# Router logits by linearity, the residual norm fused into the add, the shared expert in feature order, and top two by eight-largest and index instructions

## What was changed

- The router's weights are centred once (each expert's mean over the features is taken off). x and the attention's result are each multiplied with them in feature order, and the logits are put together in token order on VectorE with the two norms' factors. The split-precision logits, their bias on ScalarE and the transposes back are gone.
- The attention's norm is one statistic over all 8 tiles. VectorE adds the scaled result to x straight from PSUM; the norm's shift is left out of x1 and comes back in the output's norm. The variance of x1 comes from ScalarE's Square with an accumulated sum.
- The two largest come from `max` and `max_index`, once for each tile.
- The shared expert runs in feature order on 512 tokens at a time, in plain float32, ahead of the routed loop. The loop has 16 pairs in place of 20, and its first two steps have no `down`.

The diff, cut to its core:

```diff
-    SP_PAIRS = NJ // 2
-    PAIRS = SP_PAIRS + TILES // 2
+    PAIRS = TILES // 2
-    WARM_START, WARM_ROUTER, WARM_UP, WARM_TOKENS, WARM_GATHER, WARM_GATHERED = 13, 7, 9, 11, 4, 5
+    WARM_START, WARM_UP, WARM_RANKS, WARM_GATHER, WARM_GATHERED = 13, 9, 5, 4, 5
...
+            def x_transposed(b):
+                pe.wait_ge(a_ready, (b + 1) * C)
+                for j in range(JB):
+                    pe.wait_ge(x_in[2 * b + j // (JB // 2)], 16)
+                    for c in range(C):
+                        last = pe.transpose(bank[XT_BANKS[b][c]][:, j * P:(j + 1) * P],
+                                            x_tok[:, b * JB + j, c * P:(c + 1) * P], ident[:])
+                last.then_inc(xT_psum, 1)
+            def token_logits(dst, src, b):
+                for j in range(b * JB, (b + 1) * JB):
+                    for c in range(C):
+                        last = pe.matmul(dst[:, j * E:(j + 1) * E], src[:, c, j * P:(j + 1) * P], wr_centred[:, c, :],
+                                         start=c == 0, stop=c == C - 1)
+                last.then_inc(logits_psum, 1)
             att_transposed(0, 0)
+            x_transposed(0)
             att_transposed(1, 2)
+            x_transposed(1)
+            pe.wait_ge(xT_ready, C)
+            token_logits(att_logits, e_feat, 0)
+            token_logits(att_logits, e_feat, 1)
+            token_logits(x_logits, x_feat, 0)
+            pe.wait_ge(xT_ready, B * C)
+            token_logits(x_logits, x_feat, 1)
...
-            keep_warm(WARM_UP)
-            turn(0)
-            turn(1)
-            keep_warm(WARM_ROUTER)
-            turn(2)
-            turn(3)
-            logits(0)
-            logits(1)
-            logits_by_token(0)
-            logits_by_token(1)
-            pe.wait_ge(x1_ready, NJ - 1)
-            pe.wait_ge(w_lo_pool, 1)
-            gate_up(0)
-            gate_up(1)
+            pe.wait_ge(x1_ready, JB + 2)
+            keep_warm(WARM_UP, bank[2])
+            rows_turned(0)
+            keep_warm(WARM_RANKS, bank[2])
             pe.wait_ge(chosen_ready, 1)
...
-            turn_act(0)
-            gate_up(2)
-            keep_warm(WARM_TOKENS, bank[0])
+            pe.wait_ge(shared_in, 16)
+            shared_half(0, GATE_BANK[0], 0, shared_gate)
+            shared_half(0, UP_BANK[0], 1, shared_up)
+            rows_turned(1)
+            shared_half(1, GATE_BANK[1], 0, shared_gate)
...
-            gate_up(3)
-            pe.wait_ge(token_ready, 1)
-            pe.wait_ge(slot_ready, 1)
+            shared_half(1, UP_BANK[1], 1, shared_up)
             pe.wait_ge(down_in, 16)
-            turn_act(1)
-            down(0)
-            turn_act(2)
-            down(1)
+            shared_rows(0)
+            shared_rows(1)
+            pe.wait_ge(shared_y, NJ // 2)
             keep_warm(WARM_GATHER)
             turn(FIRST)
             keep_warm(WARM_GATHERED)
...
+            def squares():
+                act.wait_ge(offset_ready, 1)
+                for j in range(NJ):
+                    act.wait_ge(x1_ready, j + 1)
+                    act.activation(rows[:, j], x_tok[:, j], ACT.Square, bias=minus_mean[:, j:j + 1],
+                                   accum_out=squares_sum[:, j:j + 1]).then_inc(squares_ready, 1)
...
+            x_features(0)
+            x_features(1)
+            roots(ATT_NORM)
+            squares()
+            roots_of_squares()
+            normalise(0)
+            xn_features(0)
+            normalise(1)
+            xn_features(1)
+            shared_silu_of(0)
             act.wait_ge(tile_hot_ready, 1)
             act.activation(tile_lo, tile_hot, ACT.Copy, scale=tok_lo).then_inc(tile_lo_ready, 1)
+            shared_silu_of(1)
+            for n in range(NJ // 2):
+                shared_out(n)
...
                 if want_shift:
-                    v.scalar_tensor_tensor(ln_t[:, i, 6, a], mv[:, i, a, 0], -1.0, ln_t[:, i, 5, a], ALU.mult, ALU.mult).then_inc(shift_ready, 1)
+                    chain(v.scalar_tensor_tensor(ln_t[:, i, 6, a], mv[:, i, a, 0], -1.0, ln_t[:, i, 5, a], ALU.mult, ALU.mult))
+                    v.tensor_tensor(ln_t[:, i, 6, a], ln_t[:, i, 6, a], ln_t[:, N_ATT, 6, a], ALU.add).then_inc(shift_ready, 1)
...
+            def add_attention(j):
+                v.scalar_tensor_tensor(x_tok[:, j], att_rows(j // JB, j % JB), ln_t[:, N_ATT, 5, j:j + 1], x_tok[:, j], ALU.mult, ALU.add
+                                       ).then_inc(x1_ready, 1)
...
+            chain(v.tensor_tensor(scaled_logits, att_logits.rearrange("p (j e) -> p j e", e=E), over_e(ln_t[:, N_ATT, 5]), ALU.mult))
+            chain(v.tensor_tensor(x1_logits, x_logits.rearrange("p (j e) -> p j e", e=E), scaled_logits, ALU.add))
+            v.wait_ge(squares_ready, NJ)
+            chain(v.tensor_scalar(ln_t[:, N_FFN, 0], squares_sum[:], 1.0 / D, LN_EPS, ALU.mult, ALU.add))
+            refine(FFN_NORM)
+            v.tensor_tensor(ln_t[:, N_FFN, 6], minus_mean, ln_t[:, N_FFN, 5], ALU.mult).then_inc(shift_ready, 1)
+            chain(v.tensor_tensor(scaled_logits, x1_logits, over_e(ln_t[:, N_FFN, 5]), ALU.mult))
+            chain(v.tensor_tensor(logits, scaled_logits, over_j(r_bias), ALU.add))
+            for j in range(NJ):
+                last = v.max(top[:, j], logits[:, j])
+            chain(last)
+            for j in range(NJ):
+                last = v.max_index(top_idx[:, j], top[:, j], logits[:, j])
+            chain(last)
             chosen_k = rt[:, 8:10]
-            for k in range(K):
...
+            chain(v.tensor_copy(top_f[:], top_idx[:, :, 0:K].rearrange("p j k -> p k j")))
+            chain(v.tensor_tensor(chosen_k, top_f[:].rearrange("p k (j o) -> p k j o", o=1).to_broadcast([P, K, NJ, E]),
+                                  expert_no.rearrange("p (a b e) -> p a b e", a=1, b=1).to_broadcast([P, K, NJ, E]), ALU.is_equal))
```

More of the change, by code:

```diff
@@ L108, in block_kernel @@
         silu_t = w_attn[:, 1].rearrange("p c (t i) -> p c t i", t=2)
+        x_feat, xn_feat = h_feat, m_feat
+        shared_act = [w_attn[:, n].rearrange("p c d -> p (c d)") for n in range(B)]
         total = s_feat[:].rearrange("p c (j d) -> p (c j) d", d=D)
         result = e_feat[:].rearrange("p c (j d) -> p (c j) d", d=D)
-        logits_t = m_feat[0:E, 0]
         ident = sb("ident", [P, P])
@@ L198, in block_kernel @@
         DVE, POOL = "dve", "pool"
-        plan = [(n % STAGES, POOL) for n in range(NX)]
+        plan = [(n % STAGES, POOL) for n in range(E)]
         N_DVE = sum(who == DVE for _, who in plan)
-        def expert_at(n):
-            return (n - 1) % NX
         def fills(n):
@@ L209, in taken_by @@
         def taken_by(who):
-            return [n for n in range(NX) if plan[n][1] == who]
+            return [n for n in range(E) if plan[n][1] == who]
         def wait_stage_free(engine, n):
@@ L226, in block_kernel @@
         QUERY_PAIR, KEY_PAIR, VALUE_PAIR = [0, 1], [3, 3], [1, 3]
+        ROUTER = bank[3]
+        att_logits, x_logits = ROUTER[:, 0:NJ * E], ROUTER[:, NJ * E:2 * NJ * E]
+        ranks = ROUTER[:, 2 * NJ * E:3 * NJ * E]
+        counts = ROUTER[:, 3 * NJ * E:3 * NJ * E + E]
+        tokens = ROUTER[:, 3 * NJ * E + E:3 * NJ * E + E + 2 * TILES]
+        XT_BANKS, XNT_BANKS = [(2, 3), (6, 7)], [(0, 1), (4, 5)]
+        GATE_BANK, UP_BANK, Y_BANKS = [2, 7], [6, 0], [1, 4, 5, 6]
         def score_bank(which, b, c):
@@ L242, in routed_steps @@
                 body(p)
[L244 removed]
+        FIRST = 0
         STEPS_BEFORE = range(FIRST - 1, FIRST + 6)
@@ L282, in _ @@
             sp.dma_start(w_attn[:, 1:3], attn_w[:, 2:4]).then_inc(wq_in, 16)
-            for n in range(NX):
+            for n in range(E):
                 stage = plan[n][0]
@@ L382, in _ @@
             project_as_ready(w_fold, h_feat, hT_ready, 1, 0, qa_psum)
+            pe.wait_ge(consts3, 3)
+            for c in range(C):
+                last = pe.matmul(bank[7][:, 0:E], one_over_d[:], wr[:, c, :], start=c == 0, stop=c == C - 1)
+            last.then_inc(router_mean, 1)
             transposed(2, 1)
@@ L427, in turn @@
                     for c in range(C):
-                        src = rows[:, 2 * p + t, c * P:(c + 1) * P] if p < SP_PAIRS else x_tiles[:, u, t, c * P:(c + 1) * P]
-                        last = pe.transpose(bank[2 + par][:, (t * C + c) * P:(t * C + c + 1) * P], src, ident[:])
+                        last = pe.transpose(bank[2 + par][:, (t * C + c) * P:(t * C + c + 1) * P],
+                                            x_tiles[:, u, t, c * P:(c + 1) * P], ident[:])
                 last.then_inc(t_done, 1)
@@ L500, in _, with rows_turned @@
-            turn(2)
-            turn(3)
-            logits(0)
-            logits(1)
-            logits_by_token(0)
-            logits_by_token(1)
-            pe.wait_ge(x1_ready, NJ - 1)
-            pe.wait_ge(w_lo_pool, 1)
-            gate_up(0)
-            gate_up(1)
+            def rows_turned(b):
+                for j in range(JB):
```

(169 more changed lines are left out.)

147 lines of the change are left out of this document (62 added, 85 removed).

## The program it belongs to

```python
x = x + LN(attention(LN(x)))                 # attention has its own layer norm inside
h = LN(x)
logits = h @ Wr.T + bias                     # 1024 x 16
topk_val, topk_idx = top_k(softmax(logits), 2)
w = topk_val / (sum(topk_val) + 1e-9)
routed = sum over the two chosen e of  w_e * ((silu(h @ Wg[e]) * (h @ Wu[e])) @ Wd[e])
shared = (silu(h @ sWg) * (h @ sWu)) @ sWd
x = x + LN(routed + shared)
```

## Baseline

| | |
|---|---|
| time, median of 3 | 173.31 us (173.22 to 173.53) |
| the profiled execution's own time | 173.38 us |
| its span | 171.3 us |
| TensorE matmul busy | 122.7 us (72%) |
| VectorE busy | 106.3 us (62%) |
| GpSimd busy | 90.1 us (53%) |
| ScalarE busy | 78.4 us (46%) |
| chain that ended last | TensorE 55%, VectorE 19%, GpSimd 11% |

### Profiler output for the unedited kernel

The page is one execution under the profiler, slowest core; times in us unless marked ns, Lnnn a source line. Parts: engine busy times, 40 slices in busy tenths (PEclk is TensorE's granted clock), DMA queues, the critical chain, the costliest instruction groups (busy, mean ns, idle before and its releaser), DMA issues.

```text
span 171.3 us, 2441 instructions
## 1 busy us (share of the span) xinstructions
PE 122.7 (72%) x660; PEld 84.6 (49%) x661; DVE 106.3 (62%) x267; ACT 78.4 (46%) x161; POOL 90.1 (53%) x101
## 2 busy tenths in 40 slices
PE   5999999999940599978879999999999820000000
PEld 1475444434430244866559999999899710000000
DVE  1777675999998994698515354353445331478573
ACT  2065928694905675502324554555455550013041
POOL 7202894999793800003777777777300006777650
PEclk9999999999995589999999999999999997555555
DMA  4993453265920025000244356759985351345414
GB/s 138 289 407 102 172 131 118 64 183 140 363 79 2 0 72 173 4 0 0 63 94 123 94 157 185 213 148 137 138 129 188 122 186 56 98 109 169 120 32 151
DMA packets 15242, 22.04 MB, mean 129 GB/s; under 512 B 1664, under 2 KB 11008, under 8 KB 15232
## 3 DMA queue, kind: packets, MB, share of 16 engines
q1 hardware_dynamic: 12928, 15.62, 28.0%
q0 software_dynamic: 2304, 6.29, 17.2%
HBM read 15.62 MB, written 6.29 MB: 128 GB/s over the span
## 4 chain that ended last, share of the span: by engine, by line
PE 55%; DVE 19%; POOL 11%; issue 6%; DMA 5%; ACT 1%; SPq 0%; DVEq 0%; POOLq 0%
PE bank L442 14%; PE bank L333 10%; PE bank L463 9%; PE bank L373 5%; PE bank L429 5%; POOL h_feat L1133 5%; POOL m_feat L1133 4%; DVE p_feat L840 3%; PE bank L452 2%; PE bank L342 2%; PE bank L352 2%; POOL s_feat L1124 2%; PE bank L483 2%; DMA m_feat<-y_slots,slot_of 2%; DVE stats L856 2%
## 5 line engine op out<-in xcount | busy, mean ns | idle before, releaser
L1124 POOL DMA_INDIRECT s_feat<-normed,token_of x32 | 30.5, 952 | 12.1 <-issue 8.8
L873 DVE TENSOR_TENSOR xl<-bank,xh 128x512 fp32r<-128x512 f32 x20 | 13.6, 689 | 24.0 <-ACT xh L639 24.0
L373 PE MATMUL bank<-ones_bf 128*128 128x512 bf16 x49 | 15.8, 482 | 8.6 <-DVE x_tok L861 6.5
L442 PE MATMUL bank<-w_hi,xh 128*128 (+1 forms) x78 | 21.8, 302 | 0.0
L333 PE MATMUL bank<-h_feat,w_attn 128*128 128x512 f32 x48 | 21.3, 592 | 0.0
L463 PE MATMUL bank<-w_down,act_rows 128*128 (+1 forms) x78 | 20.6, 387 | 0.6 <-ACT act_rows L654 0.5
L442 PE MATMUL bank<-w_lo,xh 128*128 (+1 forms) x78 | 20.2, 281 | 0.0
L1133 POOL DMA_INDIRECT h_feat<-y_slots,slot_of x8 | 7.8, 978 | 22.6 <-DMA y_slots<-p_feat 20.5
L1078 POOL TENSOR_TENSOR w_lo<-w_stage,w_hi 128x512 fp32r<-128x512 f32 x9 | 11.2, 1266 | 8.8 <-DVE rows L783 8.4
L442 PE MATMUL bank<-w_hi,xl 128*128 (+1 forms) x78 | 15.6, 282 | 0.0
L574 ACT ACTIVATE ln_t<-ln_t 128x4 f32<-128x4 f32 (+2 forms) x9 | 1.8, 204 | 29.0 <-DVE ln_t L768 29.0
(11 more groups left out here) (146 smaller groups left out, 253.1 us busy)
## 6 DMA issues: line engine op xcount, KB each, us to landing
y_slots<-p_feat SPq DMA_DIRECT2D x16, 256.0 KB, 2.3
w_stage<-expert_w SPq DMA_DIRECT2D x9, 256.0 KB, 3.3
w_down<-expert_w SPq DMA_DIRECT2D x1, 2176.0 KB, 9.4
rows<-expert_w SPq DMA_DIRECT2D x8, 256.0 KB, 3.0
x_tok<-x SPq DMA_DIRECT2D x4, 256.0 KB, 4.1
w_attn<-attn_w SPq DMA_DIRECT2D x2, 512.0 KB, 6.6
normed<-rows SPq DMA_DIRECT2D x2, 512.0 KB, 2.9
out<-e_feat SPq DMA_DIRECT2D x2, 384.0 KB, 2.7
```

The costliest lines, as they stand in the source:

```text
L373: pe.matmul(unused[:], ones_bf[:], warm_rows, start=True, stop=True)
L442: last = pe.matmul(dst, a[:, u, t, c, :], w[:, bass.ds(experts[t], 1), c * GU:(c + 1) * GU], start=n == 0, stop=n == len(parts) - 1)
L873: v.tensor_tensor(xl[:, u].rearrange("p t c s -> p (t c s)"), bank[2 + par][:], xh[:, u].rearrange("p t c s -> p (t c s)").bitcast(F32), A ...
L1124: g.indirect_dma_start(out=x_tiles[:, p % RING, t], out_offset=None, in_=normed, in_offset=bass.IndirectOffsetOnAxis(token_of[:, m:m + 1], ...
```

## Measured

New time over old: 0.9842, so faster.

The changed kernel takes 170.51 us (median of 4, 170.39 to 170.94); the kernel before took 173.28 us beside it. The ratio is 0.9842, 95% interval 0.9822 to 0.9862: faster by 2.8 us, a third of the 8.6 us that were forecast, and outside the forecast range. Ratios compare fast executions alone, and one execution further on (169.45 us, of the kernel without the shared expert) was slow and is left out of its ratio.

The account below looks back on a forecast made before the run. A serial chain of small steps, not an engine's throughput, was taken as the bound. Gathers 7.2 us earlier, plus 1.6 in the loop, minus 0.2 in the output norm, gave 8.6 us: 164.7 us, range 162.0 to 168.0.

Parts of the forecast that it names:

- the router's chain is serial and gets shorter: From the attention's last product to the chosen experts: one serial chain of small steps, choice ready near 65.5, 8 us earlier.
- ScalarE's copies, silu and its table load stand ahead of tile_lo: Between the choice of experts and token_of, 7.5 us before: this ScalarE work was priced at 0.5 to 1 us more.
- The linear logits on TensorE hide behind the squares: In the router, before the choice: TensorE's logit matmuls were to add no time beside ScalarE's eight squares.
- ScalarE's squares: In the second norm's statistics: eight squares beside eight adds on VectorE, at 0.55 us each plus overhead, ending near 60.5.
- the new search: In the router, after the logits: eight max and eight max_index were to take about 2 us.
- the masks: In the router, after max and max_index: priced at 1 us, with the choice then ready near 65.5.
- Two downs and a turn fewer: In the routed loop: two downs (0.91 and 1.04 us) and one activation turn saved, 1.6 us net.
- the gathers' pace takes some back: In the routed loop: the pace of gathered rows reduces the saving, leaving 1.6 us; no separate size was given.
- The output norm's extra add: At the kernel's end: one add in the output norm's last refinement, costing 0.2 us.
- The way to end slower, a fallen clock in the first pairs of the loop: TensorE idles longer before the loop, four pairs run at half clock: 12 us more, about 176 us; chance of slower 0.04.

## Looking back

### Why the prediction was wrong

The kernel became faster by 2.8 us because the path from the attention's last product to the choice of experts shrank from 23.8 to 16.8 us; it became faster by no more because 4.0 of those 7.0 us came back between the choice and the list of tokens. The main cause of that is the place of the shared expert's work in the queues: with the token search moved ahead of it, and nothing else changed, the kernel took 167.98 us, 2.7 us better than the change as it stands. By the two spans some 6 us of the forecast gain are missing: 3.0 to 3.5 of them in this stage, 1.4 in the choice of experts, which came 6.6 us earlier and not 8, and the rest in the routed loop and at its ends.

- **Right: the router's chain is serial and gets shorter.** From the attention's last product to the choice it takes 7.0 us less, where 8 were forecast (the choice before was put at 73.4; its operation ends at 73.62). By the two traces the gain comes from overlap. Before, transposes, a split into two parts, logits, their bias and transposes back stood behind the norm; now the logits run beside the norm and the squares. This is read from the traces; that part was not undone by itself. No term was given to the start, which grew by 0.36 us: the matmuls that centre the router's weights stand in it with 0.35.
- **Wrong, the step that cost most: "ScalarE's copies, silu and its table load stand ahead of tile_lo", priced at 0.5 to 1 us.** (`tile_lo` is the operand that ScalarE makes for the matmuls that find each slot's token.) The stage from the choice to the list of tokens took 4.0 us longer. The right things were named, and the term was mis-sized. ScalarE's own work there takes 2.9 us, with 1.28 for the table load and 0.60 for the silu. Begun when ScalarE came free, at 70.03, it would have ended about 1.2 us after `tile_lo`'s input was there (71.71; an estimate from these rows), not far from the price. But the copies wait for TensorE, which did the gate and the up matmuls of the first batch, 3.54 us, before it turned the second batch's rows. So they started at 72.95, and `tile_lo` at 75.84, 4.1 us behind its input; in the kernel before it started at once. The page PSUM — Partial Sum Buffer of the Trainium skill says, under Engine vs sequencer instructions, that the queues of ScalarE, VectorE and GpSimd are strictly first in, first out; the trace agrees. With the search first the stage took 8.5 us and not 11.25, and the kernel got back 2.7 us; about 1.0 us more of the 4.0 is the wait of the ranks (TensorE's count of the tokens that chose an expert before each token) for five warming matmuls, which are there to keep TensorE's clock up (choice ready at 67.01, ranks at 67.97). No run left these five out.
- **Wrong: "The linear logits on TensorE hide behind the squares."** ScalarE's squares, from which the second norm's variance comes, ended at 60.14 us, close to the forecast 60.5; the logits at 61.79. The first half of the logit matmuls took 3.50 us at the full clock; all of them at that pace would have ended near 59.1 (52.06 and twice 3.50) and been hidden. The clock fell to half, 1.2 GHz, early in the second half, which took 6.1 us. With that half left out (the first half's logits used in its place, so that other experts are chosen), the kernel took 169.19 us, 1.5 better, and with the token search first as well 165.50, 5.2 better. That the logits were on the path is shown by this; that they would have been hidden at the full clock is worked out, as no run kept the clock up: with eight of the warming matmuls moved in between the logits it fell all the same, and the kernel took 171.03 us.
- **Right in size: the new search.** The eight largest and the indices of the eight tiles took 2.0 us (forecast about 2), the masks 0.96 (forecast 1). But no gain from them can be measured: with the old search put back the kernel took 171.04 us (169.81 to 172.0), the same within the interval, and by the rows the ranks wait for the warming matmuls in either case.
- **Partly: the loop.** Two downs and a turn fewer were to give 1.6 us; it gave 0.9. Ahead of it, the stage from the list of tokens to the first routed matmul took 0.4 us longer; TensorE waited there for the shared expert's last output until 83.7 us. That the gathers' pace takes some back was said and is seen: the third pair waited 0.76 us for its rows. The output norm's extra add is there (0.17 us), but what grew at the end, 0.5 us, lies in the final gathers.
- **The way to end slower, a fallen clock in the first pairs of the loop, did not happen.** The granted clock was 1.00 from 84 us on, through the loop. It fell where the prediction named no risk, in the logits.

### What to carry to other kernels

When work is moved off a serial chain, look at where its pieces land in each engine's queue: an operation on the chain that stands behind them waits for all that they wait for, on other engines too. Issue the chain's few operations first, and let the moved work fill in behind them. A matmul count that hides at the full clock may not at half, so price small matmuls at both; and matmuls that only keep the clock up are themselves in the queue, ahead of what they are to help.

### What the runs showed of the hardware

- A TensorE busy throughout by the records lost its clock all the same: the 64 records of float32 matmuls with 16 columns, each with weights of 128x128, ran at 0.11 us apiece at 2.4 GHz and at 0.21 at 1.2 GHz (32 in 6.83 us, in the kernel with the old search). The fall came between 55 and 58 us, differently from kernel to kernel, and the full clock came back between 62 and 69 us; the time of its return alone moved the start of the ranks by 1.15 us between two kernels with the same work up to there.
- A float32 matmul of 512 columns shows as two records of 0.44 us: the shared expert's four matmuls of one batch took 3.54 us at the full clock.
- The eight-largest instruction on 128x16 took 0.09 us each in a row of eight; the index shows as a pair of instructions, about 0.15 us together.
- A square of 128x256 with its sum takes a second record of 0.19 us to read the sum out, and still kept a pace of 0.49 us.
- The switch to silu cost 1.28 us, in the kernel before and in the changed one. The page ScalarE activation tables: per-element evaluation and per-set limits of the Trainium skill gives 1283 ns for a switch between table sets, under What a function is on this engine; the trace agrees.
